# Recurrent slots of a decoder block: sigmoids as clamped exponentials, norm roots on ScalarE, two of four squares on GpSimd

## The edit

Five things change in the slots. (1) The sigmoids are made of exponentials: with c = 40 or 22, relu(x + c) and then exp(c - relu(x + c)) give e^-x with x held above -c. The time mix's gate is not inverted alone: VectorE multiplies the denominator by 1 + e^-x, and the product of the numerator with the gate goes. The channel mix's sigmoid goes on to ln(1 + e^-x) and exp of its negative, four activations in a row. (2) All these functions lie in one table, so ScalarE's table loads in the slots go. (3) The norms' roots in the slots are an Ln (with eps as its bias) and an Exp on ScalarE, and VectorE no longer adds eps. (4) Squares 0 and 2 of the four of the channel mix are made by GpSimd as products of the tile with itself. (5) The bound TOP on one argument goes from 40 to 22. The other norms keep GpSimd's power, and the first time mix of pairs 1 to 3, which lies under the experts, keeps its tanh and its gated numerator.

```diff
-TOP = 40.0
+TOP = 22.0
...
+LEAST, LEAST_IN_DEN = 40.0, 22.0
+
+POOL_SQUARES = (0, 2,)
...
-                    order = []
-                    for time_mix, channel_mix in slots(0):
-                        order += [part[0] for part in (time_mix, channel_mix) if part]
-                    seen = [0, 0]
+                    for time_mix, channel_mix in slots(p):
+                        if channel_mix:
+                            c, m = channel_mix
+                            for f in POOL_SQUARES:
+                                pool.wait_ge(sig["relu"][c], past("relu", p) + FF * m + f + 1)
+                                nc.gpsimd.tensor_tensor(kf[c][:, f, :], kf[c][:, f, :], kf[c][:, f, :],
+                                                        ALU.mult).then_inc(sig["pool_squared"][c], 1)
+
+                    seen = [2 * LAYERS, 2 * LAYERS]
                     def root(s):
                         seen[s] += 1
                         pool.wait_ge(sig["var"][s], past("var", p) + seen[s])
...
-                    seen[:] = [1 if p else 0, 0]
-                    for s in order[1 if p else 0:]:
-                        root(s)
...
-                        pe.wait_ge(sig["squared"][c], past("squared", p) + FF * m + f + 1)
+                        if f in POOL_SQUARES:
+                            pe.wait_ge(sig["pool_squared"][c], past("pool_squared", p) + len(POOL_SQUARES) * m
+                                       + POOL_SQUARES.index(f) + 1)
+                        else:
+                            pe.wait_ge(sig["squared"][c], past("squared", p) + (FF - len(POOL_SQUARES)) * m
+                                       + f - sum(g < f for g in POOL_SQUARES) + 1)
                         return token_major(c, kf[c][:, f, :], W[:, LAYER_W * m + WCV + f, :], 1, f == 0, f == FF - 1)
...
                             last.then_inc(sig["cr"][c], 1)
+                            pe.wait_ge(sig["relu"][c], past("relu", p) + FF * m + 2)
                             features_out(c, m, 0)
...
-                            nc.scalar.activation(sr[s][:, :], ps[s][:, 3, :], ACT.Sigmoid).then_inc(sig["sr"][s], 1)
+                            own(s, act_done(s, nc.scalar.activation(sr[s][:, :], ps[s][:, 3, :], ACT.Relu,
+                                                                    bias=FLOOR[:, 0:1])))
+                            nc.scalar.activation(sr[s][:, :], sr[s][:, :], ACT.Exp, scale=-1.0,
+                                                 bias=FLOOR[:, 0:1]).then_inc(sig["sr"][s], 1)
...
                     def decays(p, s, l):
-                        nc.scalar.preload_act_table_set("natural_log_exp_and_others")
-
+                        if (s, l) == (0, 0):
+                            nc.scalar.preload_act_table_set("natural_log_exp_and_others")
...
+                    roots = [1 if p else 0, 0]
+
+                    def root(s):
+
+                        roots[s] += 1
+                        act.wait_ge(sig["var"][s], past("var", p) + roots[s])
+                        own(s, act_done(s, nc.scalar.activation(veps[s][:, :], mvar[s][:, :, 1], ACT.Ln,
+                                                                bias=EPSILON[:, 0:1])))
+                        nc.scalar.activation(rstd[s][:, :], veps[s][:, :], ACT.Exp, scale=-0.5).then_inc(
+                            sig["root"][s], 1)
 
...
-                            square(c, m, 0)
                             square(c, m, 1)
...
-                            square(c, m, 2)
                             square(c, m, 3)
                             act.wait_ge(sig["cr"][c], past("cr", p) + m + 1)
-                            nc.scalar.activation(sr[c][:, :], ps[c][:, 0, :], ACT.Sigmoid).then_inc(sig["sig"][c], 1)
+                            own(c, act_done(c, nc.scalar.activation(sr[c][:, :], ps[c][:, 0, :], ACT.Relu,
+                                                                    bias=FLOOR[:, 1:2])))
+                            own(c, act_done(c, nc.scalar.activation(sr[c][:, :], sr[c][:, :], ACT.Exp, scale=-1.0,
+                                                                    bias=FLOOR[:, 1:2])))
+                            own(c, act_done(c, nc.scalar.activation(sr[c][:, :], sr[c][:, :], ACT.Ln, bias=1.0)))
+                            nc.scalar.activation(sr[c][:, :], sr[c][:, :], ACT.Exp, scale=-1.0).then_inc(
+                                sig["sig"][c], 1)
+                        if time_mix:
+                            root(s)
+                        if channel_mix:
+                            root(c)
 
...
+                    def slot_stats(s):
+                        for b in range(ROWS):
+                            n = done(s, nc.vector.bn_stats(stats[s][:, b, :], x[s][:, b, :]))
+                        return n
+
+                    def slot_variances(s, n):
+
+                        need(s, n)
+                        for b in range(ROWS):
+                            last = nc.vector.bn_aggr(mvar[s][:, b, :], stats[s][:, b, :])
+                        last.then_inc(sig["var"][s], 1)
+
...
-                        nc.vector.tensor_tensor(den[s][:, :, :], zz[s], before(sbb[s]), ALU.add).then_inc(
-                            sig["den"][s], 1)
+                        if p and (s, l) == (0, 0):
+                            nc.vector.tensor_tensor(den[s][:, :, :], zz[s], before(sbb[s]), ALU.add).then_inc(
+                                sig["den"][s], 1)
+                        else:
+                            need(s, done(s, nc.vector.tensor_tensor(den[s][:, :, :], zz[s], before(sbb[s]), ALU.add)))
+                            dve.wait_ge(sig["sr"][s], past("sr", p) + l + 1)
+                            nc.vector.scalar_tensor_tensor(
+                                den[s][:, :, :], sr[s][:, :].rearrange("p (b t) -> p b t", t=P), 1.0, den[s][:, :, :],
+                                ALU.add, ALU.mult).then_inc(sig["den"][s], 1)
...
-                        need(s, done(s, nc.vector.tensor_tensor(num[s][:, :, :], num[s][:, :, :], before(sa[s]),
-                                                                ALU.add)))
-                        dve.wait_ge(sig["sr"][s], past("sr", p) + l + 1)
-                        rows = sr[s][:, :].rearrange("p (b t) -> p b t", t=P)
+                        n_sr = done(s, nc.vector.tensor_tensor(num[s][:, :, :], num[s][:, :, :], before(sa[s]),
+                                                               ALU.add))
                         if p and (s, l) == (0, 0):
+                            need(s, n_sr)
+                            dve.wait_ge(sig["sr"][s], past("sr", p) + l + 1)
                             n_sr = done(s, nc.vector.scalar_tensor_tensor(
-                                num[s][:, :, :], rows, 1.0, num[s][:, :, :], ALU.add, ALU.mult))
-                        else:
-                            n_sr = done(s, nc.vector.tensor_tensor(num[s][:, :, :], num[s][:, :, :], rows, ALU.mult))
+                                num[s][:, :, :], sr[s][:, :].rearrange("p (b t) -> p b t", t=P), 1.0, num[s][:, :, :],
+                                ALU.add, ALU.mult))
                         dve.wait_ge(sig["inv"][s], past("inv", p) + l + 1)
                         need(s, n_sr)
                         nc.vector.tensor_tensor(num[s][:, :, :], num[s][:, :, :], den[s][:, :, :],
...
-                            variances(c, x, EPS)
+                            slot_variances(c, slot_stats(c))
```

More of the change, by code:

```diff
@@ L58 @@
 WROWS = 2 * EXPERTS + SHARED
+LEAST, LEAST_IN_DEN = 40.0, 22.0
+POOL_SQUARES = (0, 2,)
 SIGNALS = [
     "x_loaded", "ctx_loaded", "bias_loaded", "stored",
-    "var", "rstd", "xn", "xT", "h", "r_ready", "k_ready", "v_ready", "sr", "kp", "args",
-    "decays", "den", "inv", "act_own", "rwkv", "wo", "mixed2", "kf", "relu", "squared", "cr", "sig", "cv", "x_new",
+    "var", "rstd", "root", "xn", "xT", "h", "r_ready", "k_ready", "v_ready", "sr", "kp", "args",
+    "decays", "den", "inv", "act_own", "rwkv", "wo", "mixed2", "kf", "relu", "squared", "pool_squared", "cr", "sig", "cv", "x_new",
     "qT", "kT", "vT", "q_kept", "k_kept", "v_kept", "bias_split", "s_ready", "s_max",
@@ L76 @@
     {name: 16 for name in ("x_loaded", "ctx_loaded", "stored")}, bias_loaded=32,
-    **{name: 2 * LAYERS + 2 + ROUNDS for name in ("var", "rstd")}, xn=2 * LAYERS + 1, rows_out=1,
+    var=2 * LAYERS + 2 + ROUNDS, xn=2 * LAYERS + 1, rows_out=1,
     **{name: 2 * LAYERS + 1 + ROUNDS for name in ("xT", "h")},
-    **{name: LAYERS for name in ("r_ready", "k_ready", "v_ready", "sr", "kp", "den", "inv", "act_own", "rwkv", "wo",
+    **{name: LAYERS for name in ("r_ready", "k_ready", "v_ready", "sr", "kp", "den", "inv", "rwkv", "wo",
                                  "mixed2", "cr", "sig", "cv")},
     **{name: 3 * LAYERS for name in ("args", "decays")},
-    **{name: FF * LAYERS for name in ("kf", "relu", "squared")},
+    **{name: FF * LAYERS for name in ("kf", "relu")},
```

(44 more changed lines are left out.)

## The program it belongs to

```python
x = layernorm(x, ln0_w, ln0_b)
for l in range(4):
    h = layernorm(x, ln1_w[l], ln1_b[l]); hh = time_shift(h)
    xk, xv, xr = (h * m[l] + hh * (1 - m[l]) for m in (tmk, tmv, tmr))
    k, v = xk @ Wk[l].T, xv @ Wv[l].T
    sr = sigmoid(xr @ Wr[l].T)
    rwkv = sr * wkv(time_decay[l], time_first[l], k, v)   # per channel, along time:
    #   out = (e1 * aa + e2 * vv) / (e1 * bb + e2), then aa, bb decay and take in the token
    x = x + rwkv @ Wo[l].T
    h = layernorm(x, ln2_w[l], ln2_b[l]); hh = time_shift(h)
    xk, xr = (h * m[l] + hh * (1 - m[l]) for m in (cmk, cmr))
    kf = square(relu(xk @ Wck[l].T))                      # 512 features
    x = x + sigmoid(xr @ Wcr[l].T) * (kf @ Wcv[l].T)
```

## The kernel as it stood

| what | before |
|---|---|
| median of three runs (lowest to highest) | 1512.17 us (1511.86 to 1512.79) |
| the profiled execution: its own time, span | 1507.21 us, 1505.4 us |
| busy share PE / DVE / ACT / POOL | 87% / 71% / 52% / 15% |
| chain that ended last, by engine | PE 46%, DVE 34%, ACT 11%, POOL 4%, issue 3% |
| the same chain, GpSimd's root of the norms (L432) | 3% |
| loads of ScalarE's function tables on L843 and L908 (before the decays, before the channel mix's sigmoid) | 32 of 1283 ns, 28 of 1283 ns |
| one slot in the middle of a pair, from the start of its norms to those of the next (445.28 to 468.19 us) | 22.91 us |
| slots with both mixes | 28: seven in each of four pairs |
| VectorE's products of that slot, 128x512: of two tensors, of a scalar and two tensors | 0.69 us, 0.75 us |
| ScalarE, 128x512: a square (L868), a sigmoid (L908) without its table | 619 ns, 597 ns |
| ScalarE, 128x24: an exponential (L971) | 223 ns |

### Its profile

How to read it: one execution, slowest core, us unless ns; L and a number is a source line. 1 busy time by engine, 2 the same in 40 slices (tenths; PEclk the granted TensorE clock), 3 DMA queues, 4 the chain that set the end, 5 groups by cost and what they waited for, 6 DMA issues and landing times.

```text
span 1505.4 us, 24878 instructions
## 1 busy us (share of the span) xinstructions
PE 1308.0 (87%) x9856; PEld 925.6 (61%) x9856; DVE 1064.4 (71%) x2882; ACT 789.2 (52%) x1179; POOL 222.5 (15%) x228
## 2 busy tenths in 40 slices
PE   0899988799889999789979999878997999887995
PEld 0667666566567676566647676655655676665663
DVE  4777775478788777558877778646778777754776
ACT  3555644455546556355636556536555556444662
POOL 3011010043120010004321010002422110100003
PEclk9999999999999999999999999999998999999997
DMA  5000000000000000000000000000000000000000
GB/s 179 0 1 1 1 8 22 2 1 1 8 22 1 1 1 22 9 2 1 1 8 22 1 1 1 29 2 1 1 8 22 1 1 1 8 9 2 1 1 15
DMA packets 13680, 15.66 MB, mean 10 GB/s; under 512 B 2158, under 2 KB 10748, under 8 KB 13436
## 3 DMA queue, kind: packets, MB, share of 16 engines
q1 hardware_dynamic: 12508, 8.82, 2.0%
q10 hardware_dynamic: 1056, 5.24, 0.9%
HBM read 11.97 MB, written 2.10 MB: 9 GB/s over the span
## 4 chain that ended last, share of the span: by engine, by line
PE 46%; DVE 34%; ACT 11%; POOL 4%; issue 3%; DVEq 0%; POOLq 0%
PE ps L488 15%; PE ps L483 11%; DVE stats L1019 4%; DVE xn L1039 4%; PE ps L493 4%; PE ps L494 4%; ACT kf L917 3%; POOL rstd L432 3%; DVE sa L1121 2%; DVE sbb L1110 2%; ACT L843 2%; PE ps L607 2%; PE ps L478 2%; DVE mvar L1022 2%; PE ps L596 2%
## 5 line engine op out<-in xcount | busy, mean ns | idle before, releaser
L432 POOL TENSOR_TENSOR rstd<-veps,HALF 128x4 f32<-128x4 f32 x96 | 106.0, 1105 | 1194.8 <-DVE veps L1031 1031.9
L806 ACT ACTIVATE hp<-ps,VECS 128x512 f32<-128x512 f32 x64 | 49.8, 778 | 265.1 <-PE ps L478 265.1
L499 PE MATMUL ps<-CONST 128*128 128x128 f32 x1440 | 175.7, 277 | 0.0
L499 PEld LDWEIGHTS ps<-CONST 128*128 128x128 f32 x1440 | 169.8, 194 | 4.4 <-issue 3.5
L488 PE MATMUL ps<-mr,WE 128*128 128x512 f32 x256 | 135.6, 612 | 0.0
L1071 DVE TENSOR_REDUCE smax<-ps 128x16 f32<-128x2048 f32 x32 | 73.3, 2289 | 87.6 <-PE ps L573 87.6
L483 PE MATMUL ps<-W,kf 128*128 128x128 f32 x1024 | 125.2, 275 | 0.0
L488 PE MATMUL ps<-mk,W 128*128 128x512 f32 x256 | 118.7, 607 | 4.5 <-DVE mk L1054 4.5
L483 PEld LDWEIGHTS ps<-W,kf 128*128 128x128 f32 x1024 | 119.5, 192 | 3.0 <-issue 3.0
L1285 DVE SCALAR_TENSOR_TENSOR x<-ps,gt,x 128x128 f32<-128x128 f32 x352 | 98.9, 343 | 16.6 <-PE ps L483 16.5
L493 PE MATMUL ps<-hp,W 128*128 128x512 f32 x192 | 105.3, 631 | 0.9 <-ACT hp L806 0.9
(11 more groups left out here) (172 smaller groups left out, 2609.5 us busy)
## 6 DMA issues: line engine op xcount, KB each, us to landing
W<-wl ACTq DMA_DIRECT2D x4, 832.0 KB, 5.5
x<-xs SPq DMA_DIRECT2D x8, 256.0 KB, 3.4
ctxs<-ctxT SPq DMA_DIRECT2D x8, 256.0 KB, 3.3
kf<-bias_rows SPq DMA_DIRECT2D x8, 256.0 KB, 2.7
out<-xn SPq DMA_DIRECT2D x8, 256.0 KB, 2.3
WE<-we ACTq DMA_DIRECT2D x1, 1536.0 KB, 9.1
ROWB<-rows SPq DMA_DIRECT2D x1, 268.0 KB, 5.6
kf<-wx ACTq DMA_DIRECT2D x1, 192.0 KB, 7.7
```

What stands on the lines that cost most here:

```text
L432: nc.gpsimd.tensor_tensor(rstd[s][:, :], veps[s][:, :], HALF[:, :], ALU.pow).then_inc(sig["rstd"][s], 1)
L499: nc.tensor.matmul(ps[s][:, bank, 0:P], IDENT, IDENT, start=True, stop=True)
```

## Timing with the edit

Change in run time: +0.85%.

The changed kernel takes 1524.32 us (median of 4 runs, 1522.70 to 1525.89) against 1512.01 us for the kernel before on the same chip (4 runs): a ratio of 1.0085, 95% interval 1.0067 to 1.0104, so it is slower by about 0.85%. The profiled execution took 1522.7 us.

What follows compares the result with a forecast made beforehand. No engine is full; a chain through TensorE, ScalarE and VectorE bounds each slot. 25 slots at 1.1 us, three at 0.8 and four at 0.3 save 31 us, giving 1481 us (1472 to 1494 in 8 cases of 10).

Steps and rivals of the forecast that it cites:

- The decays start without the table load, VectorE's first product moves up by 0.44 us: Slot's decays: without the 1.28 us table load, VectorE's first product moves from 454.36 to about 453.92, 0.44 us sooner.
- The eps step and GpSimd's power at a slot's end fall away, 0.9 us: Slot's end: two eps steps of 0.2 go, a 1.02 us root becomes two activations of about 0.5 together; 0.9 us.
- Scaling the denominator costs 0.75 us: VectorE's gating: scaling costs 0.75 us where a product of 0.69 goes, so gating ends some 0.4 us sooner.
- the 1.3 forecast for VectorE: VectorE in each slot: the earlier gating, 0.4 us, and the slot's end, 0.9 us, together save 1.3 us.
- Neither GpSimd's squares nor the long sigmoid should bind: In a slot: squares of about 1.3 us and the channel's four-activation sigmoid are ready ahead of their readers.
- the strongest way to a slower kernel: GpSimd's squares and VectorE block each other; slots lose 1.3 us against 1.1 gained; about 1518 us; slower by over 0.2%: 0.05.
- TensorE's slack lets a slot shrink by 1.1 us: TensorE in a slot: 0.69 us of slack behind the transposes, with 0.4 ahead, allows about 1.1 us less.
- The three slots at a pair's start gain 0.8 us each: Three slots at a pair's start: gain only 0.8 us each, because GpSimd's output rows bind the first half.
- The closing slots gain 0.3 us: Four closing slots: gain only 0.3 us each, since attention runs through them.
- the 25 slots from which most of the gain was forecast: The 25 slots outside the three pair starts and four closing slots: forecast to gain 1.1 us each.

## Looking back

### Why the prediction was wrong

The prediction was 1481 us, faster by 2%; the kernel took 1524.32, slower by 0.85%.

**The main cause** is that GpSimd's two squares a slot run beside VectorE's work on the denominator, which sets the slot's length, and hold it up. The scaling of the denominator takes 1312 ns in the changed kernel and 692 without the squares; the sum before it 877 and 685. With the squares alone put back on ScalarE the changed kernel takes 1494.76 us, 0.9912 of the kernel before: about 26 us less, which by itself turns slower into faster. Conversely, these squares alone moved to GpSimd in the kernel before made it 1542.53 us, a ratio of 1.0231. The second cause is worth about 14 us: with one root moved from ahead of stream 1's keys to behind the first exponentials of attention, and the squares still on GpSimd, the kernel took 1510.5 us, 0.999 of before. With both undone it took 1479.74 us, 0.9806 of before.

Step by step:

- *The decays start without the table load, VectorE's first product moves up by 0.44 us.* Right: the product follows the arguments without a wait.
- *The eps step and GpSimd's power at a slot's end fall away, 0.9 us.* Right in every slot with both mixes: Ln and Exp of four columns take 0.31 and 0.21 us in the chain, and these norms have no eps step left on VectorE.
- *Scaling the denominator costs 0.75 us.* This is the term that was mis-sized: 0.69 us without GpSimd's squares, but 1.41 us in a middle slot beside them. The sum ahead of it grew by 0.2 us as well. Together that is 0.9 us of the 1.3 forecast for VectorE.
- *Neither GpSimd's squares nor the long sigmoid should bind.* This is the step that failed. It asked only whether the squares would be ready in time, and they were: TensorE never waited for GpSimd in the changed kernel. It did not ask what they do to VectorE while they run. The prediction did name GpSimd and VectorE holding each other up as the strongest way to a slower kernel, at a chance of 0.05 for all such ways, and that is what happened, in another form: it priced it as late features' products in every slot, and it was slow operations of VectorE. That its 1518 us lies near the 1524.32 measured is luck: it lets every slot grow by 0.2 us, where the middle slots shrank by 0.46 and the loss came in at the first slots and in attention.
- *TensorE's slack lets a slot shrink by 1.1 us.* Close once the squares are gone from GpSimd, and a little too careful: a middle slot took 21.65 us with all squares on ScalarE, 1.26 less than the 22.91 before.
- *The three slots at a pair's start gain 0.8 us each.* Wrong with the squares, close without: they took 1.3 to 1.6 us more than before (25.88 instead of 24.51 in one), and 0.75 to 0.95 less (23.57) once all squares were on ScalarE. TensorE waited there 2.35 us for the gated numerator instead of 1.71, and its granted clock was 0.79 behind that wait, where it had been 1.00. With the changed kernel's root moved and nothing else, TensorE waited 1.56 us in one such slot, kept the full clock behind that wait, and the slot took 24.27 us; the two others took 25.88 and 25.83.
- *The closing slots gain 0.3 us.* Wrong, and by attention, not by the slots: those together changed by 0.6 us, but the attention behind them took 4.5 to 5.6 us more in each pair, 20.6 us in all, because the new root stands ahead of the keys in ScalarE's list and kept ScalarE idle for 6.64 us (2.76 at that place before) until a variance was there that VectorE had not made. GpSimd had nothing else to do in that place; ScalarE had the keys and the exponentials of the other stream behind it. Adding this one wait to the kernel before, with no other change, made it 1532.29 us, a ratio of 1.0146. The prediction had put the new instructions on the path of their own stream and had not looked at what stood behind them in the queue.
- Part of the time goes by TensorE's clock. In one closing slot TensorE's granted clock was 0.89 and 0.81 in the two stretches from its start, where it was 1.00 before, and eight feature products took 5.36 us instead of 3.70; in the attention behind it the clock was 0.57 from 619 to 627 us, where TensorE had stood idle for 3.7 us of the 10.5 before. That is half rate, 1.2 instead of 2.4 GHz, for a part of each stretch. The closing slot's dip isn't peculiar to the change: the kernel before had it in two of its four pairs (0.83 and 0.87, 0.97 and 0.74 in the same stretches, the slots 23.82 and 24.05 us instead of 22.35), and with both causes undone it was there again (0.73 from 572.5 to 578.5 us, the slot 23.90 us). Why a slot dips in one pair and not in another stays open.

The trace tells more of how the two engines meet. The product that reads one of its tensors from PSUM (460.43 us, beside the first square) took its usual 0.66 us; the operations with both tensors in SBUF did not keep theirs. The Trainium skill, page "GPSIMD Engine Reference", section "Key points", says that GpSimd shares its SBUF interfaces with VectorE and contends with VectorE's instructions that have two SBUF inputs. The trace agrees, down to the operation spared. The page "SBUF — State Buffer" of the Trainium skill, section "SBUF: two separate sides", goes further: the shared pair is an exclusive lock, held for a whole instruction by whoever starts first. That fits in the main: in the middle slot the scan that began at 459.29 us, ahead of the first square (460.27), kept its 1.23 us, and the scaling ended at 463.34, which is 0.55 us behind the last square, less than its own 0.69. Since spans on GpSimd are rough, these runs can't show whether the block is whole. No run moved the squares to another moment of the slot, so whether GpSimd could make them at no cost stays open.

### What to carry to other kernels

Before work goes to an idle engine, ask what the busy engine does at that moment and from where it reads: here two squares of 1.2 us on GpSimd cost a middle slot 0.93 us against leaving them out, while on ScalarE, which looked fuller (busy 52% of the time against 15%), they cost 0.13 us. When an operation with a wait moves to another in-order engine, read that engine's list behind the new place; a wait harmless on GpSimd cost 14 us in front of attention's keys. Check the few odd stretches (a pair's first slot, its closing slot, attention) as carefully as the many equal ones: in four pairs the closing slots with the attention behind them gave back 21 us, where the 25 slots from which most of the gain was forecast had gained about 9.

### What the runs showed of the hardware that was not expected

- A 128x512 product on GpSimd beside VectorE's two-tensor operations: the scaling went from 692 to 1312 ns, a scan of 516 columns from 1226 to 1960 ns on average.
- GpSimd's squares in the same kernel take 1.04 us at the least and 1.20 on average (1.97 in the longest), so on average GpSimd is held up less than VectorE.
- Two squares on GpSimd alone, in the kernel before, made it 2.3% slower although they relieved ScalarE of 1.2 us a slot.
- Behind an idle time of 2.35 instead of 1.71 us ahead of TensorE's output products in a pair's first slot, the granted clock was 0.79 instead of 1.00 (for part of the time the lower level, 1.2 instead of 2.4 GHz), and the same eight products took 2.02 us instead of 1.16.
- ScalarE's Relu and Exp with a bias from SBUF take 671 and 722 ns (stream c's gate) where the plain ones take 591 and 630. The channel mix's sigmoid of four activations is thus 2.65 us of ScalarE's time, and 2.75 us from its start to its end in the middle slot (465.09 to 467.84 us), where VectorE's reader at 469.18 does not wait for it.
